# A graph layer kernel: GRU products in quarters in the index stage, flag chain and second aggregate copy moved

### What is the reference?

```python
# layer 0: edge-weighted aggregation and a GRU cell
agg = einsum('ij,jh,ijh->ih', adj, x, T)
gi = agg @ w_ih.T + b_ih
gh = x @ w_hh.T + b_hh                    # the recurrent products, constant in agg
r = sigmoid(ir + hr);  z = sigmoid(iz + hz)
n = tanh(in_ + r * hn)
x = layernorm(x + (1 - z) * n + z * x)
# layer 1: graph attention with 4 heads
h = einsum('ni,hid->hnd', x, W)
energy = leaky_relu(s_src[:, :, None] + s_dst[:, None, :], 0.2)
attention = softmax(where(adj > 0, energy, NEG_INF))
x = layernorm(x + einsum('hij,hjd->hid', attention, h))
```

### What does the change do?

The products for the third and the first gate are split in four column blocks that stand between steps of the index stage; the second stays whole at the end of it. Dummy matmuls of constants (`keep_clock`) are added at three places. The transposes of w_ih stand behind the fourth index. The edge totals are formed earlier on TensorE, the flag is computed between column one-hots, and two scalings (`a_bd`) go from VectorE to ScalarE. In the sparse branch ScalarE copies the second aggregate ahead of the scaled h.

```diff
@@ -382,17 +382,21 @@
             nc.scalar.copy(x3[:, 1], xres[:]).then_inc(s_xmid, 1)
             squares(0)
             squares(1)
+            act.wait_ge(s_hnp, 1)
+            act.wait_ge(s_bias, 32)
+            nc.scalar.activation(hn_sb[:].rearrange("h t p -> h (t p)"), bank[1], ACT.Identity, bias=bias_h[:, 2:3])\
+                .then_inc(s_hn, 1)
             act.wait_ge(s_ihp, 1)
             nc.scalar.copy(wT[:].rearrange("h g p -> h (g p)"), bank[1]).then_inc(s_ihT, 1)
             squares(2)
             squares(3)
+            act.wait_ge(s_ac, 16 * NH)
+            act.wait_ge(s_head, 1)
+            nc.scalar.activation(a_bd[:, 0], headmask[:], ACT.Copy, scale=a_col[:, 0:1])
+            nc.scalar.activation(a_bd[:, 1], headmask[:], ACT.Copy, scale=a_col[:, 1:2]).then_inc(s_abd, 1)
             act.wait_ge(s_wap, 1)
             nc.scalar.copy(wa, bank[1][:, 0:2 * NH]).then_inc(s_wa, 1)
             keep_xr(0)
-            act.wait_ge(s_hnp, 1)
-            act.wait_ge(s_bias, 32)
-            nc.scalar.activation(hn_sb[:].rearrange("h t p -> h (t p)"), bank[1], ACT.Identity, bias=bias_h[:, 2:3])\
-                .then_inc(s_hn, 1)
             keep_xr(1)
             act.wait_ge(s_brz, 1)
 
@@ -447,8 +451,8 @@
                 nc.scalar.copy(rrow[:, 1:VS + 1], bank[7][0:16, 0:VS]).then_inc(s_rr, 1)
                 act.wait_ge(s_emp, 1)
                 nc.scalar.copy(empty16[:], empty[:]).then_inc(s_emp16, 1)
+                keep_agg(1)
                 scaled_h(0, h_parts[:, 0], s_h)
-                keep_agg(1)
                 gates(1)
                 ready(ACT.Sqrt, 2)
                 deviation(1)
@@ -558,11 +562,12 @@
                     source_rows(c)
                 target_rows(k)
 
-            def hidden(k, at):
+            def hidden(k, at, ts):
                 pe.wait_ge(s_xT, 1)
                 pe.wait_ge(s_hhT, 1)
-                return nc.tensor.matmul(at, whhT[:, k], xT[:].rearrange("h t p -> h (t p)"), start=True, stop=(k == 2),
-                                        skip_group_check=True)
+                cols = slice(ts.start * P, ts.stop * P)
+                return nc.tensor.matmul(at[:, cols], whhT[:, k], xT[:, ts.start:ts.stop].rearrange("h t p -> h (t p)"),
+                                        start=(ts.start == 0), stop=(k == 2), skip_group_check=True)
 
             def gates(g):
 
@@ -596,10 +601,18 @@
                     mm = nc.tensor.transpose(tiles4[3][:, t], x1[:, t], ident[:])
                 mm.then_inc(s_x1Tp, 1)
 
+            def keep_clock(n):
+
+                for _ in range(n):
+                    nc.tensor.matmul(bank[4], ident16[:], ones_adj[:], start=True, stop=True)
+
             pe.wait_ge(s_ctri, 1)
             pe.wait_ge(s_cid, 2)
+            pe.wait_ge(s_ones, 3)
+            keep_clock(8)
             pe.wait_ge(s_tw, 1)
             base(0)
+            keep_clock(5)
             select(0)
             select(1)
             pe.wait_ge(s_x, 16)
@@ -615,48 +628,54 @@
             for k in range(3):
                 mm = nc.tensor.transpose(bank[0][:, k * P:(k + 1) * P], whh_sb[:, k], ident[:])
             mm.then_inc(s_hhp, 1)
+            keep_clock(1)
             select(2)
             select(3)
+            hidden(2, bank[1], range(0, 1))
+            hidden(2, bank[1], range(1, 2))
             base(2)
+            hidden(2, bank[1], range(2, 3))
+            hidden(2, bank[1], range(3, 4)).then_inc(s_hnp, 1)
             index(2)
             select(4)
+            hidden(0, bank[0], range(0, 1))
+            index(3)
             pe.wait_ge(s_wih, 32)
+            pe.wait_ge(s_hn, 1)
             for k in range(3):
                 nc.tensor.transpose(bank[1][:, k * P:(k + 1) * P], wih_sb[:, k], ident[:])
             nc.tensor.transpose(bank[1][:, 3 * P:4 * P], wcat[:, 0:H], ident[:]).then_inc(s_ihp, 1)
-            index(3)
             select(5)
             select(6)
+            hidden(0, bank[0], range(1, 2))
             base(3)
             source_rows(0)
+            hidden(0, bank[0], range(2, 3))
             index(4)
             pe.wait_ge(s_ihT, 1)
             pe.wait_ge(s_abd, 1)
             nc.tensor.matmul(bank[1][:, 0:2 * NH], wT[:, 3], a_bd[:].rearrange("p k n -> p (k n)"),
                              start=True, stop=True).then_inc(s_wap, 1)
+            pe.wait_ge(s_basec, Q)
+            pe.wait_ge(s_sq, Q)
+            nc.tensor.matmul(bank[6][:, 0:2 * Q], ones_f[:], tot_in[:, 3:5].rearrange("p k t -> p (k t)"),
+                             start=True, stop=True).then_inc(s_totp, 1)
             source_rows(1)
-            target_rows(0)
             select(7)
             select(8)
+            target_rows(0)
             pe.wait_ge(s_wa, 1)
             pe.wait_ge(s_ones, 3)
             nc.tensor.matmul(bank[1][:, 0:H + 2 * NH], part128[:], wcat[:], start=True, stop=True).then_inc(s_cmp, 1)
             source_rows(2)
             index(5)
             select(9)
-            pe.wait_ge(s_basec, Q)
-            pe.wait_ge(s_sq, Q)
-            pe.wait_ge(s_xT, 1)
-            nc.tensor.matmul(bank[6][:, 0:2 * Q], ones_f[:], tot_in[:, 3:5].rearrange("p k t -> p (k t)"),
-                             start=True, stop=True).then_inc(s_totp, 1)
-            index(6)
+            hidden(0, bank[0], range(3, 4))
             source_rows(3)
             target_rows(1)
+            index(6)
             pe.wait_ge(s_wcc, 1)
-            hidden(2, bank[1]).then_inc(s_hnp, 1)
-            hidden(0, bank[0])
-            pe.wait_ge(s_hn, 1)
-            hidden(1, bank[1])
+            hidden(1, bank[1], range(Q))
             pe.wait_ge(s_flag, 1)
             sparse = pe.value_load(flag[0:1, 0:1], min_val=0, max_val=1)
 
@@ -976,10 +995,6 @@
             dve.wait_ge(s_xmid, 1)
             nc.vector.tensor_tensor(x3[:, 2], xres[:], x3[:, 1], ALU.subtract).then_inc(s_xlo, 1)
             scan(3)
-            dve.wait_ge(s_ac, 16 * NH)
-            dve.wait_ge(s_head, 1)
-            nc.vector.tensor_scalar(a_bd[:, 0], headmask[:], a_col[:, 0:1], None, ALU.mult)
-            nc.vector.tensor_scalar(a_bd[:, 1], headmask[:], a_col[:, 1:2], None, ALU.mult).then_inc(s_abd, 1)
             col_onehot(5)
             col_onehot(6)
             keep_base(3)
@@ -987,23 +1002,24 @@
             held_slots(3)
             positions(3)
             row_onehot(3)
-            col_onehot(7)
-            col_onehot(8)
-            edge_index(5)
+            dve.wait_ge(s_bias, 32)
+            link(nc.vector.tensor_tensor(bias_rz[:], bias_i[:, 0:2], bias_h[:, 0:2], ALU.add))
             nc.vector.tensor_scalar(empty[:], tot_in[:, 3], 0.0, None, ALU.is_equal).then_inc(s_emp, 1)
-            col_onehot(9)
+            nc.vector.tensor_scalar(bias_rz[:], bias_rz[:], 0.5, None, ALU.mult).then_inc(s_brz, 1)
             dve.wait_ge(s_totp, 1)
             link(nc.vector.tensor_copy(totals[:], bank[6][:, 0:2 * Q]))
-            edge_index(6)
+            nc.vector.tensor_reduce(most[:], totals[:, 0:Q], AX, ALU.max)
+            link(nc.vector.tensor_reduce(both[:], totals[:].rearrange("p (k t) -> p k t", k=2), AX, ALU.add))
+            col_onehot(7)
+            nc.vector.tensor_tensor(same[:], both[:, 0:1], both[:, 1:2], ALU.is_equal).then_inc(s_same, 1)
+            col_onehot(8)
+            dve.wait_ge(s_same, 1)
+            nc.vector.scalar_tensor_tensor(flag[:], most[:], float(CAP), same[:], ALU.is_le, ALU.mult).then_inc(s_flag, 1)
+            edge_index(5)
+            col_onehot(9)
             dve.wait_ge(s_cmp, 1)
             nc.vector.tensor_tensor(wcc[:], wcat[:], bank[1][:, 0:H + 2 * NH], ALU.subtract).then_inc(s_wcc, 1)
-            nc.vector.tensor_reduce(most[:], totals[:, 0:Q], AX, ALU.max)
-            link(nc.vector.tensor_reduce(both[:], totals[:].rearrange("p (k t) -> p k t", k=2), AX, ALU.add))
-            link(nc.vector.tensor_tensor(same[:], both[:, 0:1], both[:, 1:2], ALU.is_equal))
-            nc.vector.scalar_tensor_tensor(flag[:], most[:], float(CAP), same[:], ALU.is_le, ALU.mult).then_inc(s_flag, 1)
-            dve.wait_ge(s_bias, 32)
-            link(nc.vector.tensor_tensor(bias_rz[:], bias_i[:, 0:2], bias_h[:, 0:2], ALU.add))
-            nc.vector.tensor_scalar(bias_rz[:], bias_rz[:], 0.5, None, ALU.mult).then_inc(s_brz, 1)
+            edge_index(6)
 
             def gated(g):
                 ts = slice(2 * g, 2 * g + 2)
```

More of the change, by code:

```diff
@@ L245, in build_gnn @@
         s_ihT = sem("s_ihT"); s_abd = sem("s_abd"); s_wap = sem("s_wap"); s_wa = sem("s_wa")
-        s_sq = sem("s_sq"); s_totp = sem("s_totp"); s_flag = sem("s_flag"); s_emp = sem("s_emp"); s_emp16 = sem("s_emp16")
+        s_sq = sem("s_sq"); s_totp = sem("s_totp"); s_same = sem("s_same"); s_flag = sem("s_flag"); s_emp = sem("s_emp"); s_emp16 = sem("s_emp16")
         s_rrp = sem("s_rrp"); s_rr = sem("s_rr"); s_new = sem("s_new")
```

### What did one profiled run look like?

The page is one execution under the profiler, slowest core; times in us unless marked ns, Lnnn a source line. Parts: engine busy times, 40 slices in busy tenths (PEclk is TensorE's granted clock), DMA queues, the critical chain, the costliest instruction groups (busy, mean ns, idle before and its releaser), DMA issues.

```text
span 66.3 us, 1461 instructions
## 1 busy us (share of the span) xinstructions
PE 44.1 (67%) x537; PEld 37.5 (57%) x537; DVE 44.7 (67%) x159; ACT 21.3 (32%) x46; POOL 14.8 (22%) x27
## 2 busy tenths in 40 slices
PE   0001396639569996999999896497998989960000
PEld 0000383437459995619899673387986979940000
DVE  4736999979997376650105797769469846999730
ACT  0800233741900210062217650569266018000100
POOL 2930006705781845740000005000000000000000
PEclk9999999999999999999999999999999999999555
DMA  0665980110112020130000000000000123000032
GB/s 0 175 142 177 382 191 4 40 40 0 45 40 49 0 57 22 40 69 10 10 0 0 0 0 0 0 10 0 0 0 0 34 53 81 10 0 10 0 87 81
DMA packets 4617, 3.08 MB, mean 46 GB/s; under 512 B 2016, under 2 KB 3808, under 8 KB 4608
## 3 DMA queue, kind: packets, MB, share of 16 engines
q1 hardware_dynamic: 3488, 2.30, 12.0%
q0 software_dynamic: 320, 0.66, 4.2%
q10 hardware_dynamic: 800, 0.00, 0.6%
HBM read 2.43 MB, written 0.26 MB: 41 GB/s over the span
## 4 chain that ended last, share of the span: by engine, by line
DVE 41%; issue 23%; PE 16%; DMA 5%; ACT 4%; POOL 3%; POOLq 2%; DVEq 1%; ACTq 0%
DVE prefix L903 7%; DMA adj_i<-in_adj 5%; PE bank L544 5%; DVE colhot L937 5%; POOL edge L341 3%; DVE posm L921 3%; ACT h_parts L425 2%; DVE st L1066 2%; PE bank L522 2%; DVE x1n L1175 2%; PE bank L730 2%; POOLq L39 2%; DVE vals L1154 1%; DVE zmax L1142 1%; DVE zmax_f L1139 1%
## 5 line engine op out<-in xcount | busy, mean ns | idle before, releaser
L341 POOL DMA_INDIRECT edge<-in_L_gnn_edge_table,eidx x10 | 11.2, 1125 | 13.8 <-DVE eidx L945 12.0
L544 PE MATMUL bank<-x,colhot 128*128 128x128 bf16 x120 | 9.2, 237 | 0.3 <-ACT xr L377 0.3
L544 PEld LDWEIGHTS bank<-x,colhot 128*128 128x128 f16 x120 | 8.2, 108 | 1.5 <-issue 1.2
L730 PE MATMUL bank<-h_parts,colhot 128*128 128x128 bf16 x120 | 7.6, 218 | 0.0
L730 PEld LDWEIGHTS bank<-h_parts,colhot 128*128 128x128 f16 x120 | 7.1, 96 | 0.2
L512 PE MATMUL bank<-rowhot,posm 128*128 128x128 f16 (+1 forms) x48 | 5.1, 278 | 3.0 <-DVE rowhot L926 3.0
L512 PEld LDWEIGHTS bank<-rowhot,posm 128*128 128x128 f16 x48 | 4.0, 136 | 3.5 <-DVE posm L921 1.8
L937 DVE TENSOR_TENSOR colhot<-bank,slot 128x512 f16<-128x512 f32 x8 | 5.1, 677 | 1.0 <-PE bank L512 1.0
L903 DVE TENSOR_TENSOR_SCAN prefix<-ones_adj,adj_i 128x512 f16<-128x512 f16 x4 | 4.9, 1218 | 1.3 <-DMA adj_i<-in_adj 1.3
L492 PE MATMUL bank<-prefix,upper 128*128 128x2 f16 x4 | 0.7, 184 | 7.0 <-DVE prefix L903 7.0
L1088 DVE TENSOR_TENSOR eprod<-edge,xr 128x128 f32<-128x128 f32 x10 | 2.5, 286 | 3.8 <-ACT xr L377 2.9
(11 more groups left out here) (169 smaller groups left out, 96.6 us busy)
## 6 DMA issues: line engine op xcount, KB each, us to landing
adj_i<-in_adj SPq DMA_DIRECT2D x4, 256.0 KB, 5.3
x_il<-in_x SPq DMA_DIRECT2D x1, 256.0 KB, 6.2
x1n<-x SPq DMA_DIRECT2D x4, 64.0 KB, 2.5
out<-out_sb SPq DMA_DIRECT2D x2, 128.0 KB, 2.3
whh_sb<-in_L_gnn_w_hh SPq DMA_DIRECT2D x1, 192.0 KB, 6.7
wih_sb<-in_L_gnn_w_ih SPq DMA_DIRECT2D x1, 192.0 KB
edge<-in_L_gnn_edge_table,eidx POOLq DMA_INDIRECT x10, 2.7
wcat<-in_L_gnn_W SPq DMA_DIRECT2D x1, 64.0 KB
```

The costliest lines, as they stand in the source:

```text
L341: nc.gpsimd.indirect_dma_start(out=edge[:, c], out_offset=None, in_=edge_table, in_offset=bass.IndirectOffsetOnAxis(ap=eidx[:, c:c + 1], a ...
L544: nc.tensor.matmul(x_bank[k % 2][:, i * P:(i + 1) * P], cols_at(jb, c), x3[:, s, jb], start=(jb == 0 and s == 0), stop=(jb == Q - 1 and s ...
L730: mm = nc.tensor.matmul(hg_at(c), cols_at(jb, c), h3[:, s, jb], start=(g == 0 and s == 0 and c % 4 == 0 and jb == 0), stop=False, skip_gro ...
```

### How long did it take before?

| what | before |
|---|---|
| median of 3 runs (lowest to highest) | 68.04 us (67.89 to 68.53) |
| the profiled execution, its time and span | 68.02 us, 66.3 us |
| mean granted TensorE clock | 0.961 |
| PE busy | 44.1 us (67%) |
| VectorE (DVE) busy | 44.7 us (67%) |
| ScalarE (ACT) busy | 21.3 us (32%) |
| GpSimd (POOL) busy | 14.8 us (22%) |
| chain of waits: DVE, issue, PE | 41%, 23%, 16% |

### Did it help?

Run time went down by 5.7%.

| | before | with the change |
|---|---|---|
| median, 10 runs each | 68.20 us (67.73 to 68.54) | 64.51 us (64.01 to 66.12) |
| ratio | | 0.9433, 95% interval 0.9383 to 0.9483 |
| profiled execution, its time and span | 68.02 us, 66.3 us | 64.60 us, 62.8 us |
| PE busy | 44.1 us (67%) | 46.5 us (74%) |
| VectorE busy | 44.7 us (67%) | 44.2 us (70%) |

The columns of the profile are of a later execution of the same kernel.

The account below looks back on a forecast made before the run. TensorE's three recurrent products were taken to set the pace at the index stage's end. Moved products 1.5 us plus the copy's 0.6 made 2.1, less 0.2 for selects: 68.04 - 1.9 = 66.1 us, range 65.3 to 67.3.

Parts of the forecast that it names:

- the three products bound the end of the index stage: End of index stage: TensorE works without a gap from 27.00 to 29.97 us on three recurrent products, 2.98 us together.
- The clock was counted as granted in full: TensorE at the dummy matmuls: the clock is already granted in full, so they count zero.
- The gain of 1.99 - 0.50 = 1.5 us for the moved products: Index stage: two products leave its end as eight quarters of about 0.25 us; the sparse branch begins 1.5 us earlier.
- the 0.50 us: Stretch after 19 us that TensorE fills without a gap: two quarters landing there cost 0.50 us.
- The 14 dummy matmuls counted as zero: Dummies run before the first scan ends or while TensorE waits for VectorE, at a full clock: zero gain.
- The copy of the second aggregate: Sparse branch, ScalarE: copied first, the gate result is there by 43.02 us and VectorE becomes the limit; 0.6 us gained.
- The 0.2 us taken off for pushed-back selects: Index stage: TensorE's reordered transposes and totals push some selects back, taking 0.2 us off the 2.1 us sum.
- the flag's move gives nothing by itself: End of index stage: moving the flag forward is worth nothing alone, but must happen so the branch isn't held.

### Why the prediction came out too small

The forecast was 66.1 us, range 65.3 to 67.3, from 68.04; measured were 64.51 us. The main cause of the measured outcome is the moved products together with TensorE's clock. Two of the three recurrent products of the GRU, cut into eight quarters, went from the end of the index stage into its waits, which takes 2.0 us off the end; and with the quarters there TensorE reached its full rate at 19 us, where the kernel before has it near 23.4 us. TensorE was busy for 6.70 of the 7 us from 12 to 19 us with the quarters and without the dummy matmuls, and for 4.00 before.

The start of the sparse branch, the code behind the index stage, shows the sizes. Counted from the first product of the first adjacency tile, it began after 29.97 - 5.79 = 24.18 us before. In an execution of the changed kernel with the clock at 0.50 from about 12.6 to 26.3 us it was 29.25 - 6.00 = 23.25 us, and with the changed kernel but for its dummies, and full rate from 19 us, 27.12 - 5.68 = 21.44 us. So the new order gave 0.9 us even with a low level that lasted 3 us longer than before, and the same list with the full rate from 19 us 1.8 us more. No run has the new order with just the clock of the kernel before; an estimate from these numbers is a gain between 0.9 and 2.7 us.

Point by point:

- That the three products bound the end of the index stage, and that one would be left there: right. The branch started 2.62 us earlier.
- The clock was counted as granted in full, and so as nothing to gain: this is the step that failed. The clock column of the profile's page read 9 in every slice of that stage, but the same twelve matmuls took 1.44 us at 19 and 21 us and 0.83 us at 23.8 us in the very same profile. Eight selects took 1.02 us at 7.7 us, against 0.61 in the kernels that were at the full rate there. TensorE ran at the low level for the first third of the kernel. Where the changed kernel had a low level too, it took 65.7 to 66.5 us, inside the range; where it had the full rate, 64.0 to 64.8.
- The gain of 1.99 - 0.50 = 1.5 us for the moved products: it priced a quarter at the full rate, 0.25 us. At the low level a quarter takes 0.53 us (20.46 to 20.99 us in the execution of 66.45 us), at the full one 0.27 us (19.94 to 20.21 us without the dummies). Two of them, meant to fit a wait of 0.63 us, took 0.96 us at the low level (12.41 to 13.37 us). Yet at the full rate the quarters cost nothing at the end, and the 0.50 us wasn't lost: the last index, the small matmuls that form the last row numbers of the edge table, started at 25.91 us with the real quarters and the new order, and at 25.92 us with throwaway products in the old order; it starts at 26.05 us in the kernel before.
- The gathers that now stand ahead of the last index had no term in the sum. They are worth 0.78 us at the full rate, because TensorE does them in time that it otherwise spends waiting for VectorE's one-hots. At the low level TensorE has no such wait: the last index started only at 27.91 us.
- The 14 dummy matmuls counted as zero: right in its outcome, wrong in its reason, a clock granted in full. Without them the change took 64.31 us; alone in the kernel before they gave 68.06 against 68.00 us. They do speed up the selects at 7.7 us, but those wait for VectorE, and the clock fell again at about 14 us when little work followed.
- The copy of the second aggregate, put ahead of the scaled h on ScalarE: right, 0.6 us forecast, 0.72 us between the branch's start and g_t, the first gate step on VectorE, when it was put back (64.88 us).
- The 0.2 us taken off for pushed-back selects: not seen. With the products put back whole at the end and all else as in the change, but no dummies, the selects at 22.55 us stood where they stand in the kernel before; the last three products began at 27.47 and not at 27.00 us, in a kernel whose low level held beyond 26 us.
- That the flag's move gives nothing by itself wasn't tried alone. Together with the moved transposes, totals and copy, and without the quarters, it gave 0.4 us (67.54 against 67.95 us), no more than the copy's share; the low level held beyond 26 us there.

The clock alone is no cause either. Six throwaway products of a quarter's size in the kernel before brought the full rate at about 21 us, and the time only went from 67.95 to 67.67 us: in the old order TensorE then stood still for VectorE's one-hots (0.48 and 0.58 us), and a gather and all three products still came after the last index. The two halves need each other: the quarters provide the speed, and the new order has less left to do once VectorE's last one-hots are there.

The page "TensorE: Matmul & The Clock Gate" of the Trainium skill says under "What's actually happening" that the array's default state is throttled and that activity releases it, with two levels and none between. The rows agree on the two levels and on the low one at the start: 1.02 against 0.61 us for eight selects, 1.44 against 0.83 us for twelve gathers. That activity releases it fits the quarters and the filler, but not every execution: in the one of 66.45 us TensorE was busy for 6.46 of the 7 us from 12 to 19 us and stayed at the low level until 26.3 us. The same page warns, under "Seeing it yourself", that the recorded clock events have been seen to be unreliable and should be cross-checked. The runs bear that out: the clock column shows 1.00 in the kernel before through all of the slow stretch.

What stays open: why some executions of the changed kernel lose the clock, in the one profiled at about 12.6 us, and get it back only at 26.3 us, although TensorE hardly pauses in between. Six of 17 executions took 65.7 to 66.5 us, at a mean granted clock of 0.86 to 0.89 against 0.93 to 0.98 in the others. Without the dummies four of four executions kept to 64.26 to 64.68 us, but with the dummies and the copy put back four of four kept together as well (64.83 to 64.96 us), so the dummies aren't shown to be the cause.

### What carries over to other kernels?

Read TensorE's rate from the durations of one shape at several places, not from the clock column alone; where they differ by 1.7 times, work put into its waits may be worth more than its own length. Real work did this better than filler, because it also left the place it came from. Place matters: quarters from 12 to 19 us brought the full rate to the stretch behind them, while the gain of a burst at the start was lost by 14 us. Look also at the last wait of the stage: the gathers that were put ahead of it cost nothing there (0.78 us). Check then whether another engine becomes the limit, since a faster clock alone gave 0.7% here (filler in the old order) and about 1.8 us with the order that could use it.

### What did the runs show of the hardware that was not expected?

- The clock column reads 1.00 from the start of an execution until the clock first falls, although the matmuls run slowly (1.02 us for eight at 7.7 us in the kernel before). Where the clock has once been up and falls, it does show it: 0.50 with 1.44 us for twelve matmuls at 19 us.
- The clock fell at about 14 us in the kernel with dummies alone, after TensorE had been busy for 1.47 of 3 us and then 0.50 of 2 us, and was back only at about 24.4 us although TensorE was busy without a gap from 19 us on.
- The same program keeps or loses the clock from one execution to the next: 64.51 and 64.60 us against 66.13 and 66.22 us in four runs on one chip.
- Being busy didn't settle it. One execution stayed at the low level until 26.3 us with TensorE busy for 6.46 of 7 us from 12 to 19 us and for all of the 4 us from 22 to 26; another kept the full level at 19 us with 4.48 of those 7 us.
